# Two graph layers in one kernel: 256-column weight products, sums' loads on another queue, a plain fp32 aggregate and new places for the next batch's rows

**Profile.** One profiled execution on the slowest core, in us unless ns is written; L12 is line 12 of the kernel. 1 busy time (PEld: TensorE's weight loads), 2 busy tenths in 40 slices (PEclk: granted clock), 3 DMA queues, 4 the chain that ended last, 5 costly groups with the idle time before them and its releaser, 6 DMA issues. The chain is left out here.

```text
span 2532.2 us, 32140 instructions
## 1 busy us (share of the span) xinstructions
PE 2317.4 (92%) x10768; PEld 1911.3 (75%) x10768; DVE 1950.9 (77%) x3067; ACT 1641.2 (65%) x2717; POOL 1072.4 (42%) x803
## 2 busy tenths in 40 slices
PE   0498998999999999899899899997999999999997
PEld 0386786877777778778678688776888888888886
DVE  4587877788778688788787777844888888888887
ACT  4466656656756756656665664544888878888784
POOL 0232343333234233233234333424666766766664
PEclk9999999999999999999999999998999999999998
DMA  9547956965974985894795693221223223223231
GB/s 200 114 121 179 240 126 148 240 148 137 230 176 118 220 199 130 197 217 123 177 239 129 150 237 101 74 79 69 68 67 100 92 76 101 75 93 100 67 100 50
DMA packets 170661, 348.72 MB, mean 138 GB/s; under 512 B 30464, under 2 KB 81152, under 8 KB 155136
## 3 DMA queue, kind: packets, MB, share of 16 engines
q1 hardware_dynamic: 155136, 254.39, 41.4%
q10 hardware_dynamic: 15360, 92.29, 13.4%
HBM read 279.45 MB, written 67.11 MB: 137 GB/s over the span
## 5 line engine op out<-in xcount | busy, mean ns | idle before, releaser
L932 PE MATMUL bank<-unit_hi,feat 128*128 128x512 f32 x2048 | 816.7, 399 | 93.1 <-DVE unit_lo L733 47.4
L933 PE MATMUL bank<-unit_lo,feat 128*128 128x512 f32 x2048 | 807.6, 394 | 0.0
L934 PE MATMUL bank<-unit_hi,feat 128*128 128x512 f32 x2048 | 806.8, 394 | 0.0
L543 ACT CAST unit_hi<-at 128x1024 fp32r<-128x1024 f32 x512 | 534.8, 1048 | 401.9 <-PE bank L934 363.8
L653 POOL TENSOR_TENSOR unit_lo<-at,unit_hi 128x1024 fp32r<-128x1024 f32 x136 | 345.3, 2539 | 799.0 <-ACT unit_hi L543 799.0
L733 DVE TENSOR_TENSOR unit_lo<-at,unit_hi 128x1024 fp32r<-128x1024 f32 x376 | 472.6, 1264 | 159.9 <-ACT unit_hi L543 159.3
L932 PEld LDWEIGHTS bank<-unit_hi,feat 128*128 128x128 f32 x2048 | 390.7, 191 | 203.0 <-DVE unit_lo L733 64.9
L934 PEld LDWEIGHTS bank<-unit_hi,feat 128*128 128x128 f32 x2048 | 390.3, 191 | 83.9
L933 PEld LDWEIGHTS bank<-unit_lo,feat 128*128 128x128 f32 x2048 | 390.7, 191 | 78.3
L1307 PE MATMUL bank<-w2s,s_hi 128*128 128x512 f32 x1024 | 364.5, 400 | 3.6 <-DVE out L1200 3.6
L1134 POOL TENSOR_TENSOR sum_sq<-sum_sq,sq 128x512 f32<-128x512 f32 x224 | 292.5, 1306 | 84.3 <-ACT sq L1102 49.2
(11 more groups left out here) (95 smaller groups left out, 3074.2 us busy)
## 6 DMA issues: line engine op xcount, KB each, us to landing
sum_rows<-adj ACTq DMA_DIRECT2D x224, 256.0 KB, 4.8
x_rows<-adj SPq DMA_DIRECT2D x176, 256.0 KB, 6.5
third<-adj SPq DMA_DIRECT2D x148, 256.0 KB, 7.0
sum_rows<-adj SPq DMA_DIRECT2D x148, 256.0 KB, 7.2
agg_scratch<-agg ACTq DMA_DIRECT2D x32, 1024.0 KB, 8.9
agg_in<-agg_scratch SPq DMA_DIRECT2D x32, 1024.0 KB, 5.5
feat_x<-x SPq DMA_DIRECT2D x256, 64.0 KB, 7.1
third<-x SPq DMA_DIRECT2D x512, 32.0 KB, 2.6
```

What stands on the lines that cost most here:

```text
L543: act.copy(ring_view(unit_hi, b, c, u), at_unit(c, u)).then_inc(hi_ready, 1)
L932: pe.matmul(out, f_hi, hi[:, tt, :], start=(t == 0), stop=False)
L933: pe.matmul(out, f_hi, lo[:, tt, :], start=False, stop=False)
L934: last = pe.matmul(out, f_lo, hi[:, tt, :], start=False, stop=(t == NT - 1))
```

**Old kernel.**

| stretch of the profiled execution | us | TensorE busy | VectorE | ScalarE | GpSimd | granted clock |
|---|---|---|---|---|---|---|
| whole span | 2532.2 | 2317.4 | 1950.9 | 1641.2 | 1072.4 | 0.98 |
| start, 0 to 95 | 95 | 0.66 | 37.38 | 42.29 | 5.84 | 1.00 |
| about one batch of the aggregation, 475 to 665 | 190 | 177.48 | 151.49 | 114.76 | 65.86 | 0.98 |
| dense half, 2000 to 2500 | 500 | 496.23 | 426.50 | 400.70 | 326.70 | 0.99 |

**Computes.**

```
# 8 batches, 2048 nodes, 256 features, 1024 hidden units, all fp32; adj is symmetric in its pattern only
d = (adj.sum(-1) + 1e-5) ** -0.5
x1 = layernorm(x + (d[:, :, None] * adj * d[:, None, :]) @ (x @ w0) + bias0)
agg = eps * x1 + adj @ x1
h = silu(rmsnorm(agg @ w1 + b1) * rms_w)
y = layernorm(x1 + h @ w2 + b2)
```

**Patch.** In layer 0 the product with w0 becomes three 256-column matmuls into the same 256 columns, in place of one of 512 and one of 256; ScalarE's scaling of the second half and one VectorE addition per node tile go. SyncE, not ScalarE, issues the loads for the node sums. Layer 1's aggregate is copied out of PSUM as plain fp32 and stored so, half as many bytes; `dense` splits it after loading. Rows, sums, transposes and x of the next batch get other places in the order, and rows other buffers. One more unit of a batch is split by GpSimd.

```diff
-    agg_scratch = nc.dram_tensor("agg_scratch", [B * NJ, P, 2 * DK * CH], F32)
+    agg_scratch = nc.dram_tensor("agg_scratch", [B * NJ, P, DK * CH], F32)
...
-POOL_UNITS = ((1, 4, 7), (1, 3), (3,), (2, 5), (2, 4), (2, 6), (2, 6), (1, 3, 6))
+POOL_UNITS = ((1, 3, 5, 7), (1, 3), (3,), (2, 5), (3, 7), (2, 6), (2, 6), (1, 3, 6))
...
-PART_AT = {(5, 1): [0], (5, 3): [1], (5, 6): [2], (6, 0): [3], (6, 2): [4], (6, 4): [5], (6, 7): [6], (7, 1): [7]}
-NODE_LOAD_AT = {(1, 5): [8], (2, 1): [9], (2, 4): [10], (3, 0): [11], (3, 3): [12], (3, 7): [13], (4, 2): [14], (4, 6): [15]}
-NODE_SUM_AT = {(2, 1): [8], (2, 4): [9], (3, 0): [10], (3, 3): [11], (3, 7): [12], (4, 2): [13], (4, 6): [14], (5, 1): [15]}
+PART_AT = {(5, 2): [0], (5, 4): [1], (5, 6): [2], (6, 0): [3], (6, 2): [4], (6, 4): [5], (6, 6): [6], (7, 0): [7]}
+NODE_LOAD_AT = {(1, 4): [8], (1, 7): [9], (2, 3): [10], (2, 6): [11], (3, 2): [12], (3, 5): [13], (4, 1): [14], (4, 4): [15]}
+NODE_SUM_AT = {(1, 7): [8], (2, 3): [9], (2, 6): [10], (3, 2): [11], (3, 5): [12], (4, 1): [13], (4, 4): [14], (4, 7): [15]}
...
-ROWS_AT = {(4, 6): [0], (5, 0): [1], (5, 1): [2], (5, 2): [3], (5, 4): [4], (5, 7): [5], (6, 1): [6], (6, 3): [7],
+ROWS_AT = {(4, 5): [0], (5, 0): [1], (5, 1): [2], (5, 2): [3], (5, 4): [4], (5, 6): [5], (6, 0): [6], (6, 2): [7],
...
-        LATER_PLACES = [THIRD, X1_PLACE, SUM_PLACE] * 4 + [THIRD, X1_PLACE, SUM_PLACE, X1_PLACE]
+        LATER_PLACES = [THIRD, SUM_PLACE, X1_PLACE] * 5 + [SUM_PLACE]
...
+            def load_nodes(b, t):
+
+                rows = [adj_nodes[b + 1, t, q] for q in range(QUADS)]
+                if t == PART_TILES:
+                    wait_all((transposed, (b + 1) * NT))
+                else:
+                    wait_all((node_summed, b * NODE_TILES + t - PART_TILES))
+                for q in range(QUADS):
+                    sp.dma_start(sum_rows[QP * q:QP * (q + 1), :], rows[q]).then_inc(sum_rows_in, 16)
...
                 for ob in range(DK):
-                    last = act.copy(agg[:, 0, ob, :], agg_ps[c % 2][ob][:, :])
-                last.then_inc(agg_hi, 1)
+                    if c < NJ:
+                        last = act.copy(agg[:, 0, ob, :], agg_ps[c % 2][ob][:, :])
+                    else:
+                        last = act.copy(agg_rows[:, DK * (c % 2) + ob, :], agg_ps[c % 2][ob][:, :])
+                last.then_inc(agg_hi if c < NJ else agg_lo, 1)
...
-                    dve.scalar_tensor_tensor(x1_t, y_ps[t % TPC][:, 0:D], dinv[:, t:t + 1], y_lo[:, t % 2, :],
-                                             op0=ALU.mult, op1=ALU.add).then_inc(y_used, 1)
                     dve.wait_ge(biased, b * NT + t + 1)
-                    dve.wait_ge(y_used, b * NT + t + 3)
-                    dve.tensor_tensor(x1_t, x1_t, x_in[:, t % XS, :], ALU.add).then_inc(summed, 1)
+                    dve.wait_ge(y_ready, b * NT + t + 1)
+                    dve.scalar_tensor_tensor(x1_t, y_ps[t % TPC][:, 0:D], dinv[:, t:t + 1], x_in[:, t % XS, :],
+                                             op0=ALU.mult, op1=ALU.add).then_inc(summed, 1)
...
-                            pe.matmul(y_ps[i][:, :], agg[:, 0, k, cols], w0s[:, k, :, :].rearrange("p h d -> p (h d)"),
-                                      start=(k == 0), stop=False)
+                            for s in range(2):
+                                pe.matmul(y_ps[i][:, 0:D], agg[:, 0, k, cols], w0s[:, k, s, :],
+                                          start=(k == 0 and s == 0), stop=False)
...
+            def split_agg(m, o):
+
+                act.wait_ge(agg_here[o % 2], (used(m, o) + 1) * 16)
+                wait(act, h_done, (NJ * m + o - 1) * HK)
+                act.copy(agg_in[:, o % 2, 0, :, :], agg_raw[:, o % 2, :, :]).then_inc(ahi_ready, 1)
...
                     for h in range(HK):
+                        if h == 4 and there(m, o, -1):
+                            split_agg(*((m, o + 1) if o + 1 < NJ else (m + 1, 0)))
...
+            def split_agg(m, o):
+
+                dve.wait_ge(ahi_ready, NJ * m + o + 1)
+                dve.tensor_tensor(agg_in[:, o % 2, 1, :, :], agg_raw[:, o % 2, :, :],
+                                  agg_in[:, o % 2, 0, :, :].bitcast(F32), ALU.subtract).then_inc(agg_split, 1)
```

More of the change, by code:

```diff
@@ L89, in build @@
         w2s = in_at("w2s", [P, HK, 2, D], 2, F32R)
-        agg_in = in_at("agg_in", [P, 2, 2, DK, CH], 4, F32R)
+        agg_raw = in_at("agg_raw", [P, 2, DK, CH], 4)
+        agg_in = in_at("agg_in", [P, 2, 2, DK, CH], 14, F32R)
         x1_offset = nc.sbuf_base
@@ L100, in build @@
         rms_sb = keep("rms_sb", [P, HK])
-        agg_stored = keep_sem("agg_stored")
+        agg_stored = [keep_sem(f"agg_stored{p}") for p in range(2)]
         agg_here = [keep_sem(f"agg_here{s}") for s in range(2)]
@@ L116 @@
 LATE_TILES = 2
-FOLD_AT = (7, 1)
-DEG_AT = (7, 4)
-PART_AT = {(5, 1): [0], (5, 3): [1], (5, 6): [2], (6, 0): [3], (6, 2): [4], (6, 4): [5], (6, 7): [6], (7, 1): [7]}
-NODE_LOAD_AT = {(1, 5): [8], (2, 1): [9], (2, 4): [10], (3, 0): [11], (3, 3): [12], (3, 7): [13], (4, 2): [14], (4, 6): [15]}
-NODE_SUM_AT = {(2, 1): [8], (2, 4): [9], (3, 0): [10], (3, 3): [11], (3, 7): [12], (4, 2): [13], (4, 6): [14], (5, 1): [15]}
-T_AT = {(5, 1): [0], (5, 3): [1], (5, 6): [2], (6, 0): [3], (6, 2): [4], (6, 4): [5], (6, 7): [6], (7, 1): [7],
-        (7, 3): [8], (7, 5): [9], (7, 7): [10], (8, 2): [11], (8, 4): [12], (8, 7): [13]}
+FOLD_AT = (7, 2)
@@ new lines @@
+DEG_AT = (7, 5)
+PART_AT = {(5, 2): [0], (5, 4): [1], (5, 6): [2], (6, 0): [3], (6, 2): [4], (6, 4): [5], (6, 6): [6], (7, 0): [7]}
+NODE_LOAD_AT = {(1, 4): [8], (1, 7): [9], (2, 3): [10], (2, 6): [11], (3, 2): [12], (3, 5): [13], (4, 1): [14], (4, 4): [15]}
+NODE_SUM_AT = {(1, 7): [8], (2, 3): [9], (2, 6): [10], (3, 2): [11], (3, 5): [12], (4, 1): [13], (4, 4): [14], (4, 7): [15]}
+T_AT = {(5, 2): [0], (5, 4): [1], (5, 6): [2], (6, 0): [3], (6, 2): [4], (6, 4): [5], (6, 6): [6], (7, 0): [7],
+        (7, 2): [8], (7, 5): [9], (8, 0): [10], (8, 2): [11], (8, 4): [12], (8, 7): [13]}
@@ L125 @@
 LATE_T_AT = {(1, 1): [14], (1, 4): [15]}
-ROWS_AT = {(4, 6): [0], (5, 0): [1], (5, 1): [2], (5, 2): [3], (5, 4): [4], (5, 7): [5], (6, 1): [6], (6, 3): [7],
-           (6, 5): [8], (6, 7): [9], (7, 0): [10], (7, 2): [11], (7, 5): [12], (8, 0): [13], (8, 3): [14], (8, 7): [15]}
-EARLY_PAIRS = 2
+ROWS_AT = {(4, 5): [0], (5, 0): [1], (5, 1): [2], (5, 2): [3], (5, 4): [4], (5, 6): [5], (6, 0): [6], (6, 2): [7],
+           (6, 4): [8], (6, 6): [9], (7, 0): [10], (7, 1): [11], (7, 4): [12], (7, 6): [13], (8, 2): [14], (8, 7): [15]}
@@ L131 @@
+EARLY_PAIRS = 1
 EPS_AT = {(2, 3): [0], (3, 3): [1], (5, 2): [2], (5, 5): [3]}
-X_PAIR_AT = {(7, 1): [0], (7, 2): [1], (7, 3): [2], (7, 4): [3], (7, 5): [4], (7, 6): [5], (7, 7): [6, 7]}
-X_FEAT_AT = {(7, 6): [0], (7, 7): [1], (8, 0): [2], (8, 1): [3], (8, 2): [4], (8, 3): [5], (8, 4): [6], (8, 5): [7]}
-X1_FEAT_AT = {(3, 3): [0], (3, 4): [1], (3, 5): [2], (3, 6): [3], (4, 2): [4], (4, 3): [5], (4, 7): [6, 7]}
+X_PAIR_AT = {(7, 1): [0], (7, 2): [1], (7, 3): [2], (7, 4): [3], (7, 5): [4], (7, 6): [5], (7, 7): [6], (8, 0): [7]}
@@ L139, in aggregate @@
+X_FEAT_AT = {(7, 7): [0], (8, 0): [1], (8, 1): [2], (8, 2): [3], (8, 3): [4], (8, 4): [5], (8, 6): [6], (8, 7): [7]}
+X1_FEAT_AT = {(3, 3): [0], (3, 4): [1], (3, 5): [2], (3, 6): [3], (4, 2): [4], (4, 3): [5], (4, 6): [6], (4, 7): [7]}
 def aggregate(nc, g):
@@ L144, in aggregate @@
         g[k] for k in ("adj_rows", "adj_nodes", "x_rows", "x_pairs", "agg_scratch", "x1_scratch"))
-    ident, psum, at, w1s, w2s, x1, x1_rows, sum_rows, agg_in, agg, agg_rows = (
-        g[k] for k in ("ident", "psum", "at", "w1s", "w2s", "x1", "x1_rows", "sum_rows", "agg_in", "agg", "agg_rows"))
+    ident, psum, at, w1s, w2s, x1, x1_rows, sum_rows, agg_raw, agg, agg_rows = (
+        g[k] for k in ("ident", "psum", "at", "w1s", "w2s", "x1", "x1_rows", "sum_rows", "agg_raw", "agg", "agg_rows"))
     b1_sb, rms_sb, agg_stored, agg_here, w_ready = (
@@ L174, in aggregate @@
         x_in = third[:, 0:2, :].rearrange("p q (s d) -> p (q s) d", d=D)
-        y_lo = third[:, 2, :].rearrange("p (s d) -> p s d", d=D)
         part = sb("part", [P, NT, QUADS])
@@ L203, in aggregate @@
         THIRD, X1_PLACE, AGG_PLACE, FEAT_PLACE, SUM_PLACE = 0, 1, 2, 3, 7
-        FIRST_PLACES = [3, 4, 5, 6, 0, 2, 1, 7, 3, 4, 5, 6, 0, 2, 7, 1]
-        LATER_PLACES = [THIRD, X1_PLACE, SUM_PLACE] * 4 + [THIRD, X1_PLACE, SUM_PLACE, X1_PLACE]
+        FIRST_PLACES = [3, 4, 5, 6, 0, 2, 1, 7, 3, 4, 5, 6, 0, 2, X1_PLACE, SUM_PLACE]
+        LATER_PLACES = [THIRD, SUM_PLACE, X1_PLACE] * 5 + [SUM_PLACE]
         NODE_TILES = NT - PART_TILES
@@ L233, in aggregate @@
         y_ready = sem("y_ready")
-        ylo_ready = sem("ylo_ready")
-        y_used = sem("y_used")
         biased = sem("biased")
@@ L322, in scaled_at @@
             if c == NJ:
[L323 to L334, removed]
```

(82 more changed lines are left out.)

**Outcome.** Faster: a run takes 3.1% less time than it did.

The kernel after the change takes 2452.8 us (median of four runs, 2450.07 to 2455.32), beside 2530.91 us of the kernel before in the same runs: a ratio of 0.9691, 95% interval 0.9675 to 0.9708, or 78 us less. The profiled span went from 2532.2 to 2453.1 us, and TensorE's busy time from 2317.4 to 2287.4 us although it does the same multiplications.

A forecast was written before the change was run, and what follows sets the result against it. TensorE was taken to bound both halves, gapless except when waiting for split units. From 2532 us, minus 29 (tile and sum places), minus 24 (SyncE issuing, one addition fewer), plus 6 (dense half) gave 2485 us, range 2462 to 2508.

The forecast's parts named there:

- the long wait: Aggregation, once per batch: TensorE stands 4.86 us because ScalarE waits 3.10 us for a row tile, then does a node sum.
- both causes go with the new places and the new issuing queue: Aggregation: late row tile with node sum, and ScalarE's eight node loads per batch; removing both saves 29 and 24 us.
- 29 us to the new places of tile and sum: Aggregation: loading the row tile earlier, summing it later and moving the node sum removes 29 of 33.9 us GpSimd-split waits.
- 24 us to SyncE's issuing: Aggregation: SyncE issuing node loads, with one VectorE addition fewer per node tile, removes 24 of 42.5 us VectorE-split waits.
- a help to VectorE's splits: Aggregation: one VectorE addition fewer per node tile, counted within the 24 us taken off TensorE's waits for VectorE's splits.
- 53 us of waits: Aggregation: TensorE's waits for split units to be removed, 29 us for GpSimd's and 24 us for VectorE's.
- the weight product costs TensorE nothing: Layer 0 weight product: three 256-column matmuls take about the same as the former pair's 0.35 us.
- the dense half: Each of 32 chunks gains a 1.05 us copy and 1.26 us subtraction; they fit in the slack, with 6 us lost.
- The feared stall of 74 us: Dense half: copy ahead of bias addition, each of 32 chunks losing 2.3 us, giving 2553 us; slower was given 0.04.

**Why the prediction was wrong, and where it was right.**

**The main cause.** The kernel gains 78 us (2530.9 to 2452.8 us) mainly because the 256-column products take one VectorE addition per node tile (128 nodes) out of the chain that ends in the load of the next batch's first row tile, which waits until VectorE has summed the batch's last node tile. With these products alone the kernel took 2465.4 us. With such an addition put back behind them it took 2522.2 us; with one that takes an operand from PSUM, 2485.1 us; with only ScalarE's scaling put back, 2469.1 us. An addition with both operands in SBUF took 0.43 us alone and up to 2.65 us while GpSimd was splitting a unit. In the kernel before that made this last sum late, the row load behind it ran into the last load for the node sums (the sums of the next batch's rows), the row tile landed some 3 us too late for ScalarE, and TensorE stood 4.4 to 4.9 us per batch and then ran at half clock. Some 37 of the 57 us that the addition costs hang on its stretching; the other 20 us came with its plain length, without the long wait.

**The step that failed first: "both causes go with the new places and the new issuing queue".** The prediction named the long wait and its nearest cause rightly (a row tile that had not landed, then a node sum), and gave 29 us to the new places of tile and sum and 24 us to SyncE's issuing. With the new places alone, the kernel before came to 2517.7 us, 16 us off; with SyncE's issuing alone to 2517.2 us, 16 us off. With the places alone the long wait went but about as much idle time turned up at the weight product and elsewhere: TensorE's idle time in the aggregation fell from 84.5 to 81.1 us only, with SyncE's issuing alone to 74.3 us, and with the products alone to 42.7 us. Nor did the row load start earlier with its place a unit earlier: it was issued 18.6 to 19.1 us into its chunk, 16.5 to 17.1 us before. The prediction had asked who was late, and not why the load was issued when it was: it waits for the last node tile's sum. It counted the removed addition only as a help to VectorE's splits. The parts overlap: 68, 16 and 16 us alone add up to more than the 78 us of all together, since they cut the same waits.

**The step that made the time come out below the range: the clock was left out of the sum.** The prediction took 53 us of waits away (its rows cover 7.2 batches, not the seven and a half that it read). By the profile, TensorE's waits in the aggregation went from 84.4 us (93.1 less 8.7 for the first unit of all) to 32.0 us (30.4 + 9.5 less 7.9): 52 us. That this agrees with the 53 us is partly luck, since the larger part of it goes with the removed addition and not with the two causes that were given it. What was not summed is the pace of the matmuls behind the waits. At half clock they start 0.43 us apart in place of 0.23; that cost 24.0 us over the eight batches before and 7.7 us after, 16 us on top. And at the full clock, the starts behind waits and in a few stretches were farther apart than 0.227 us, some 24 us in sum before and 10 us after: another 14 us, whose cause no run shows. 52, 16 and 14 make 82 us, beside the 81 us that the aggregation is shorter by. The rows for it were in the trace before: behind the long wait the matmuls ran at half clock for 4 us. The Trainium skill says in "TensorE: Matmul & The Clock Gate", Part 1, that the throttled state is the default and that activity releases it; this trace agrees, with a granted clock of 0.50, 1.2 GHz, right behind the wait of 4.86 us, and 1.00 from 445 us on, with TensorE busy in between.

**Right: the weight product costs TensorE nothing.** Three 256-column matmuls take 0.35 us, as one of 512 and one of 256 columns did before.

**Right, and a little too careful: the dense half.** It was given 6 us for the split that moved there; from its first matmul to the end it takes 816.0 us in place of 814.0. A chunk takes 25.4 us (814.0 over 32), not the 27 us that the prediction read. The feared stall of 74 us, copy and subtraction ahead of the bias addition in each chunk, did not come: TensorE is busy 99% there before and after.

**Open.** The plain fp32 aggregate and the rows' other order of buffers were not run by themselves. What the change has over the 256-column products alone is 12.6 us; putting back four places of the first row tile and the last node sum in the kernel after costs 24 to 27 us, beside the 16 us that moving the places gave in the kernel before, so they seem to matter more once the VectorE addition is gone, but how the rest is shared out was not tried. Nor was it tried why the kernel after waits 1.9 to 2.9 us for VectorE's split in the first chunk of each batch after the first, its largest wait that is left there.

**What to carry to other kernels.**

When an engine waits for a transfer, ask what released the transfer, and follow that chain back to the instruction that is late, before crediting the table that moves the load. A short VectorE instruction with both operands in SBUF that meets GpSimd's SBUF work took up to six times its length here (2.65 us in place of 0.43); fusing it into the one that reads PSUM removed both. And a wait of some microseconds of a TensorE that is otherwise full had a second price at half clock here: read the distance between the matmul starts behind it, and add it to the sum.

**What was not expected of the hardware.**

In the kernel before, 22 of VectorE's 128 additions of 128x256 with both operands in SBUF took over 0.9 us, 31 us more than their plain length in sum, and each of the 22 ended about 0.28 us after a GpSimd instruction that it overlapped, a split or an addition of the bias: 2.05 us beside a split of 3.20 us. With a second addition put back behind the 256-column products, one that began 0.08 us ahead of a split took its plain 0.42 us. With one operand in PSUM none of 128 took over 427 ns. The Trainium skill, "SBUF — State Buffer", section "Who interferes with whom", says that a VectorE instruction with two SBUF inputs contends with a GpSimd instruction that reads SBUF, and one with at most one SBUF input, outside the two-port modes, does not; both halves agree with these numbers.

A load of 1 MB that was issued 0.33 us ahead of another landed 13.4 us after its issue; with 3.7 us between the two, the first landed after 7.8 us. So an issue that came 3.8 us earlier in the chunk meant a landing 9.5 us earlier.
